# Routed tiles of an expert layer fetched by a transposing transfer, x1 kept as two planes of 16-bit halves

**Profile.** One profiled execution on the slowest core, in us unless ns is written; L12 is line 12 of the kernel. 1 busy time (PEld: TensorE's weight loads), 2 busy tenths in 40 slices (PEclk: granted clock), 3 DMA queues, 4 the chain that ended last, 5 costly groups with the idle time before them and its releaser, 6 DMA issues. The chain is left out here.

```text
span 2193.2 us, 43606 instructions
## 1 busy us (share of the span) xinstructions
PE 2119.0 (97%) x13137; PEld 1944.9 (89%) x13138; DVE 1451.3 (66%) x4594; ACT 1193.5 (54%) x3955; POOL 1360.8 (62%) x1956
## 2 busy tenths in 40 slices
PE   5799999999999999999999999898999999999997
PEld 3799999999999999999999999756899999999786
DVE  5688888888888888888888888756222222222675
ACT  2567667667667667667676666652233333333222
POOL 2697667667667677677667676516762025895671
PEclk9999999999999999999999999998999999999999
DMA  6600350000000000000000000046763234674561
GB/s 156 216 23 20 120 194 21 4 23 16 9 23 16 9 23 16 9 23 15 10 23 3 22 2 1 1 105 223 256 225 105 93 122 154 203 226 134 156 183 58
DMA packets 103163, 177.51 MB, mean 81 GB/s; under 512 B 18560, under 2 KB 57152, under 8 KB 102848
## 3 DMA queue, kind: packets, MB, share of 16 engines
q1 hardware_dynamic: 69360, 100.92, 15.0%
q10 hardware_dynamic: 23328, 40.73, 5.5%
q0 software_dynamic: 10288, 33.58, 4.7%
HBM read 108.06 MB, written 67.13 MB: 80 GB/s over the span
## 5 line engine op out<-in xcount | busy, mean ns | idle before, releaser
L1030 PE MATMUL bank<-whi,xT_lo 128*128 128x384 f32 x1024 | 366.9, 358 | 4.3 <-PEq L182 3.2
L1032 PE MATMUL bank<-whi,xT_hi 128*128 128x384 f32 x1024 | 345.5, 337 | 0.0
L1031 PE MATMUL bank<-wlo,xT_hi 128*128 128x384 f32 x1024 | 345.2, 337 | 0.0
L812 POOL TENSOR_TENSOR cross<-nat,rope_tables 128x128 f32<-128x128 f32 x256 | 111.5, 435 | 364.4 <-DVE nat L661 364.4
L738 ACT COPY probT<-bank 128x128 f32<-128x128 f32 (+3 forms) x256 | 109.2, 426 | 303.4 <-PE bank L573 303.2
L1924 DVE TENSOR_TENSOR shlo<-bank,shhi 128x256 fp32r<-128x256 f32 x76 | 32.3, 424 | 271.9 <-ACT shhi L1830 271.9
L674 DVE SCALAR_TENSOR_TENSOR prob<-taken,prob 128x32 f32<-128x32 f32 (+15 forms) x256 | 206.1, 805 | 0.9 <-ACT prob L749 0.8
L1030 PE MATMUL bank<-ring_hi,xslo 128*128 128x352 f32 x600 | 200.9, 335 | 1.4 <-DVE xslo L1918 1.4
L1030 PEld LDWEIGHTS bank<-whi,xT_lo 128*128 128x128 f32 x1024 | 193.5, 189 | 5.0 <-issue 3.5
L661 DVE TENSOR_TENSOR nat<-bank,bqk 128x256 f32<-128x256 f32 x256 | 108.8, 425 | 131.8 <-PE bank L1032 129.6
L1032 PE MATMUL bank<-ring_hi,xshi 128*128 128x352 f32 x600 | 194.5, 324 | 0.0
(11 more groups left out here) (291 smaller groups left out, 6351.1 us busy)
## 6 DMA issues: line engine op xcount, KB each, us to landing
slots_in<-zeros SPq DMA_DIRECT2D x41, 512.0 KB, 6.3
xslot<-slots_in ACTq DMA_DIRECT2D x76, 256.0 KB, 2.8
slots_out<-yslot ACTq DMA_DIRECT2D x76, 256.0 KB
staged<-in_wexp SPq DMA_DIRECT2D x32, 576.0 KB, 4.3
staged<-in_wexp SPq DMA_DIRECT2D x32, 512.0 KB, 3.8
wraw<-in_wh SPq DMA_DIRECT2D x16, 768.0 KB, 4.3
slots_out<-zeros SPq DMA_DIRECT2D x9, 512.0 KB, 6.4
acc<-in_x SPq DMA_DIRECT2D x4, 1024.0 KB, 12.2
```

What stands on the lines that cost most here:

```text
L812: pool.tensor_tensor(cross[:, :, :], nat[:, a.two, :, 0:2 * ROT], sin, ALU.mult).then_inc(s_mult, 1)
L1030: pe.matmul(out, wl_, xh_, start=first, stop=False)
L1031: pe.matmul(out, wh_, xl_, start=False, stop=False)
L1032: return pe.matmul(out, wh_, xh_, start=False, stop=last)
```

**Starting point.**

| what | us |
|---|---|
| median of 3 runs (2192.22 to 2197.03) | 2194.33 |
| the profiled execution's own time | 2195.05 |
| its span | 2193.2 |
| PE busy / DVE / ACT / POOL | 2119.0 / 1451.3 / 1193.5 / 1360.8 |
| PE busy in 1700 to 1900 (routed stage) | 200.00 |
| POOL busy in 1900 to 1950, and in 1950 to 2000 | 47.38, 48.96 |

**Reference program.**

```python
scores = jax.nn.sigmoid(xf @ gate_w.T)
...
_, idx = jax.lax.top_k(masked, TOPK)          # 4 of 16 experts, from 2 of 4 groups
w = jnp.take_along_axis(original_scores, idx, axis=1)
w = w / jnp.sum(w, axis=-1, keepdims=True)
...
h = jax.nn.silu(jnp.einsum('td,edh->teh', xf, w1)) * jnp.einsum('td,edh->teh', xf, w3)
y = jnp.einsum('teh,ehd,te->td', h, w2, cw)
z = jax.nn.silu(xf @ sw1) * (xf @ sw3) @ sw2
return (y + z).reshape(b, s, d)
...
x = _layernorm(x + ffn(x))                    # x is x1; DIM 512, INTER 352
```

**Change tried.** The rows of x1 are rearranged in SBUF by GpSimd: each fp32 row of 512 becomes 512 low halves, then 512 high halves (16-bit planes), each tile written into the place of the one treated before it (the first one into `xslot`, copied to the last free place at the end). The scatter sends such rows. The routed tile is then fetched by a transposing transfer of 16-bit elements, 256 rows of 512 halves, which lands in `xslot` as the turned fp32 tile. TensorE's `turn` is gone, and ScalarE and VectorE read `xslot` instead of the bank. The load is asked for by SyncE after the subtraction of the tile before; the expert weights from 3 to 15 are asked for by GpSimd, each quarter after GpSimd has split the next quarter of the expert before; SyncE asks for the shared weights between the last experts' loads. From expert 5 on GpSimd puts the tiles of `acc` back together, two per expert, before the late shared stage reads them.

```diff
+SPLIT_ORDER = list(range(4, NT)) + list(range(4))
...
+def planes_of(acc, apart, i):
+    return apart if i == 0 else acc[:, SPLIT_ORDER[i - 1], :]
+def left_over(acc):
+    return acc[:, SPLIT_ORDER[NT - 1], :]
+def halves_of(acc, i):
+    return acc[:, SPLIT_ORDER[i], :].bitcast(U16).rearrange("p (d h) -> p d h", h=2)
+def plane(acc, apart, i, h):
+    return planes_of(acc, apart, i).bitcast(U16)[:, h * HID:(h + 1) * HID]
+def load_turned(eng, x, xs, row):
+    rows = xs.bitcast(U16).rearrange("r (h d) -> (r h) d", h=2)
+    return eng.dma_start_transpose(x[:, :].bitcast(U16).rearrange("p (k t) -> p k t", k=KC), rows[bass.ds(row, 2 * P), :])
...
@@ front, SyncE and GpSimd
-                sp.dma_start(x[:, :], xs[P:2 * P, :]).then_inc(x_in, 16)
+                load_turned(sp, x, xs, 2 * P).then_inc(x_in, 16)
...
+                for i, n in enumerate(SPLIT_ORDER):
+                    pool.wait_ge(*((s_turned, (n // TPC + 1) * KC) if n >= TPC else (s_xt, KC)))
+                    if i:
+                        pool.wait_ge(s_split, 2 * i)
+                    for h in range(2):
+                        pool.tensor_copy(plane(acc, x[:, :], i, h), halves_of(acc, i)[:, :, h]).then_inc(s_split, 1)
+                pool.wait_ge(s_split, 2 * NT)
+                pool.tensor_copy(left_over(acc).bitcast(U16), x[:, :].bitcast(U16)).then_inc(s_split, 1)
                 for m in range(POOL_BLOCKS):
                     hidden(pool, m)
                     hidden_low(pool, m)
...
@@ routed_and_close, SyncE
+                def load(g):
+                    r = sp.snap(g * (2 * P))
+                    before = sp.snap(g - 1)
+                    picks = sp.value_load(needs[0:1, bass.ds(g, 1)], min_val=1, max_val=PICK)
+                    sp.wait_ge(s_xlo, before)
+                    sp.wait_ge(s_ready, picks)
+                    sp.wait_ge(s_ready, 1)
+                    load_turned(sp, x, xs, r).then_inc(x_in, 16)
...
+                load(2)
+                weights(2)
+                ends = (first_of(sp, E - 2), first_of(sp, E - 1), first_of(sp, E))
+                at = 3
+                for i, end in enumerate(ends):
+                    with sp.Fori(at, end + 1) as g:
+                        load(g)
+                    at = end + 1
+                    if i + 1 < len(ends):
+                        weights(E + i)
@@ GpSimd
+                def weights(f, q):
+                    pool.wait_ge(s_w, (f - 1) * QUARTERS + q + 1)
+                    pool.dma_start(staged[:, quarter(q)], t["wexp"][f, :, quarter(q)]).then_inc(pool_in[q], 16)
+                def rejoin(i):
+                    if i == NT - 1:
+                        pool.tensor_copy(chid[:, :].bitcast(U16), left_over(acc).bitcast(U16)).then_inc(s_back, 1)
+                    pool.wait_ge(s_back, 1 + 2 * (NT - 1 - i))
+                    for h in range(2):
+                        pool.tensor_copy(halves_of(acc, i)[:, :, h], plane(acc, chid[:, :], i, h)).then_inc(s_back, 1)
...
+                    if f > PICK:
+                        for i in range(NT - 1 - 2 * (f - PICK - 1), NT - 3 - 2 * (f - PICK - 1), -1):
+                            if i >= 0:
+                                rejoin(i)
...
+                        if q and f + 1 < E:
+                            weights(f + 1, q - 1)
+                    if f + 1 < E:
+                        weights(f + 1, QUARTERS - 1)
@@ TensorE
-                def turn(g):
-                    pe.wait_ge(x_in, g * 16)
-                    if not isinstance(g, int):
-                        pe.wait_ge(s_xlo, g - 1)
-                    for k in range(KC):
-                        mm = pe.transpose(b_xt[:, k * P:(k + 1) * P], x[:, k * P:(k + 1) * P], ident[:, :])
-                    mm.then_inc(s_xt, 1)
...
-                        turn(g + 1)
@@ ScalarE and VectorE
-                    act.wait_ge(s_xt, g)
-                    act.copy(xhi[:, :, :], b_xt[:, :].rearrange("p (k t) -> p k t", k=KC)).then_inc(s_xhi, 1)
-
-                def load(g):
...
-                    act.dma_start(x[:, :], xs[bass.ds(r, P), :]).then_inc(x_in, 16)
+                    act.wait_ge(x_in, g * 16)
+                    if not isinstance(g, int) or g > 1:
+                        act.wait_ge(s_u3, g - 1)
+                    act.copy(xhi[:, :, :], x[:, :].rearrange("p (k t) -> p k t", k=KC)).then_inc(s_xhi, 1)
...
-                    dve.tensor_tensor(xlo[:, :, :], b_xt[:, :].rearrange("p (k t) -> p k t", k=KC),
+                    dve.tensor_tensor(xlo[:, :, :], x[:, :].rearrange("p (k t) -> p k t", k=KC),
```

More of the change, by code:

```diff
@@ L12 @@
 U32 = mybir.dt.uint32
+U16 = mybir.dt.uint16
 ALU = mybir.AluOpType
@@ L942, in feed_forward @@
         x = sb("xslot", [P, HID])
+        s_split = sem("tiles_in_planes")
         ring_hi = sb("ring_hi", [P, RING, WCOLS], F32R)
@@ L950, in feed_forward @@
         front(nc, t, bank, acc, ident, xs, zeroed, slots, pick_w, tile_expert, first_tile, needs, raw, neghalf, x, x_in,
-              ring_hi, ring_lo, staged, s_piece, s_scat, s_ready, sb, sem)
+              ring_hi, ring_lo, staged, s_split, s_piece, s_scat, s_ready, sb, sem)
         routed_and_close(nc, t, bank, acc, ident, xs, ys, tile_expert, first_tile, needs, raw, x, x_in, slots, pick_w, mv,
-                         rstd, neghalf, stats, ring_hi, ring_lo, staged, s_piece, s_scat, s_ready, sb, sem)
+                         rstd, neghalf, stats, ring_hi, ring_lo, staged, s_split, s_piece, s_scat, s_ready, sb, sem)
 QUARTER_AT = (0, 1024, 2048, 3200, WCOLS)
@@ L1051, in scatter_pick @@
             wait_for(pool, s_scat[group % 2], 16 * SCAT * (group // 2))
-        pool.indirect_dma_start(xs[:, :], bass.IndirectOffsetOnAxis(ap=slots[:, n, k:k + 1], axis=0),
-                                acc[:, n, :], None, bounds_check=MAXT * P - 1,
+        pool.indirect_dma_start(xs.bitcast(I32)[:, :], bass.IndirectOffsetOnAxis(ap=slots[:, n, k:k + 1], axis=0),
+                                planes_of(acc, left_over(acc), SPLIT_ORDER.index(n)).bitcast(I32), None, bounds_check=MAXT * P - 1,
                                 oob_is_err=False).then_inc(s_scat[group % 2], 16)
@@ L1060, in front @@
 def front(nc, t, bank, acc, ident, xs, zeroed, slots, pick_w, tile_expert, first_tile, needs, raw, neghalf, x, x_in,
-          whi, wlo, staged, s_piece, s_scat, s_ready, sb, sem):
+          whi, wlo, staged, s_split, s_piece, s_scat, s_ready, sb, sem):
     NB = SHB
@@ L1369, in _ @@
                     hidden_low(pool, m)
+                pool.wait_ge(s_split, 2 * NT + 1)
                 pool.wait_ge(s_slots, 1)
@@ L1527, in routed_and_close @@
 def routed_and_close(nc, t, bank, acc, ident, xs, ys, tile_expert, first_tile, needs, raw, x, x_in, slots, pick_w, mv,
-                     rstd, neghalf, stats, whi, wlo, staged, s_piece, s_scat, s_ready, sb, sem):
+                     rstd, neghalf, stats, whi, wlo, staged, s_split, s_piece, s_scat, s_ready, sb, sem):
     NB = SHB
@@ L1548, in routed_and_close @@
         spare = sb("spare", [P, 2], F32, st)
-        st_in = [sem(f"staged_in{q}", st) for q in range(QUARTERS)]
+        st_in = [sem(f"staged_by_sync{q}", st) for q in range(QUARTERS)]
+        pool_in = [sem(f"staged_by_pool{q}", st) for q in range(QUARTERS)]
         y_out = sem("yslot_out", st)
-        s_hi, s_w, s_xt, s_u1, s_u3, s_ht, s_dn, s_xhi, s_silu, s_hhi, s_y, s_xlo, s_h, s_hlo = (
-            sem(n, st) for n in ("w_high", "w_ready", "m_xt", "m_up1", "m_up3", "m_ht", "m_down",
+        s_hi, s_w, s_u1, s_u3, s_ht, s_dn, s_xhi, s_silu, s_hhi, s_y, s_xlo, s_h, s_hlo = (
+            sem(n, st) for n in ("w_high", "w_ready", "m_up1", "m_up3", "m_ht", "m_down",
                                  "m_xhi", "m_silu", "m_hhi", "m_y", "m_xlo", "m_h", "m_hlo"))
-        b_xt, b_ht, b_u1, b_u3, b_dn = bank[0], bank[1], bank[2], bank[3], bank[4]
+        b_ht, b_u1, b_u3, b_dn = bank[1], bank[2], bank[3], bank[4]
         SHARED = E + NSH - 1
@@ L1571, in routed_and_close @@
         s_early = sem("early_added", st)
+        s_back = sem("tiles_rejoined", st)
         s_one_hi = sem("expert_one_high", st)
@@ L1597, in staged_in @@
         def staged_in(eng, f, q):
-            extra = sum(shared_count(t["wexp"], staged, s, q) - 1 for s in range(f - E + 1))
-            eng.wait_ge(st_in[q], 16 * (f - 1 + extra))
+            shared = sum(shared_count(t["wexp"], staged, s, q) for s in range(f - E + 1))
+            if 2 < f < E:
+                eng.wait_ge(pool_in[q], 16 * (f - 2))
+            else:
+                eng.wait_ge(st_in[q], 16 * (1 + shared))
         def flat(w):
@@ L1607, in _, with weights @@
             def _(sp):
-                for f in range(2, SHARED + 1):
+                def load(g):
[6 more added lines that the diff above has]
+                    load_turned(sp, x, xs, r).then_inc(x_in, 16)
+                def weights(f):
                     for q in range(QUARTERS):
@@ L1645, in _ @@
```

(22 more changed lines are left out.)

**Forecast.** TensorE was taken to bound the routed stage: of 27 us from the turns, about 9 to 12 us remain after GpSimd's delays, with 2 us allowed for splitting copies. The sum was given as -9 us: 2185 us, range 2170 to 2280 us.

**After the run.** Slower: a run takes 2.6% more time than it did.

The changed kernel takes 2251.63 us in the median of 4 runs (2245.43 to 2252.6), against 2193.27 us for the kernel before in the same comparison: the ratio is 1.0257 (95% interval 1.0241 to 1.0273). The forecast was 2185 us, so it was wrong in direction.

The account below looks back on a forecast made before the run.

Parts of the forecast that it names:

- The turns leave TensorE and 27 us are to be won: Routed stage: removing the four turns saves TensorE 0.36 us a tile, 27 us over 76 tiles, if nothing else limits.
- A transposing load of 3 to 5 us hides under the tile, up to 4.8 us: Routed stage's single buffer: load likelier 3 to 5 us than more; hidden under a 6.35 us tile up to 4.8 us.
- The rest of the loop is 1.6 us (cast, subtraction and issue): Single-buffer loop of the routed stage: landing time plus 1.6 us, from 1.35 us plus about 0.2 us to issue.
- a load of over 6.5 us as the strongest way to the slower side: Routed loop: landing after 6.5 us makes it 8.1 us against 6.71, 1.4 us over 76 tiles, about 2300 us.
- GpSimd delays experts 13 and 14 by 15 to 20 us, after a lead of about 28 us: Late experts: GpSimd's weight requests (5.1 us an expert) and copies (up to 3.6 us each) leave about 9 to 12 us.
- the bound of 0.9 us: GpSimd at experts 5 to 12: a copy of halves costs at most 0.9 us, from half of 14.9 us over 4224 columns.
- The splitting copies ahead cost 2 us: Ahead of the routed stage: the splitting copies fit mostly before GpSimd's first hidden block; 2 us allowed.

**Why the prediction was wrong.**

**Main cause.** A fetched tile lands in one buffer, and the next load may go out only after cast and subtraction of the tile before. While experts' weights are moved and split, this loop takes 7 to 11 us against the 6.25 us that TensorE needs, because the transposing load takes up to 7.5 us there and the subtraction, which now has both inputs in SBUF, up to 2.95 us. When the buffer was freed at once by a copy into a PSUM bank, which also takes the subtraction off two SBUF inputs, the kernel went from 2251.6 to 2202.5 us: 49 of the 58 us that the change had cost. This kernel is called the opened loop below.

**The turns leave TensorE and 27 us are to be won: right, and small.** The forecast took 0.36 us a tile, the distance of the four turns. An undisturbed tile went from 6.71 to 6.25 us, so 34.5 us over 75 steps. That gain is in the measured time, but the steps stand 92 us above 6.25 us in all, which buries it.

**A transposing load of 3 to 5 us hides under the tile, up to 4.8 us: this step failed.** The loop and its bound were set up rightly. The first load took 3.56 us, against 2.39 us for the plain one before. But the load was taken as one number, while it was 5.1 to 7.5 us where it met other transfers, mostly weights, and held the loop; 28 of 75 steps were above 7 us. The kernel before gives a warning of this that the forecast did not use: it counted the median of 2.8 us, while the range of the plain load there (minimum, median, maximum) was

```profile
DMA to landing us min/median/max: 2.4/2.8/7.4
```

A plain transfer in the same place, with all waits kept, gave 2209.7 us. The Trainium skill, Advanced Engine Details and Errata, "X-Bar Transpose (TRN2)", says that these transfers are as fast as regular ones. At 256 KB they are not here: with no weights on the way the plain load took 2.5 to 2.8 us and the transposing one, in the opened loop, 3.1 to 3.5 us, and the measurement decides.

**The rest of the loop is 1.6 us (cast, subtraction and issue): this failed too.** It was copied from a row of before in which the subtraction read PSUM and SBUF, and no term stood for what the move to SBUF could add. Undisturbed it held. But with both inputs in SBUF the subtraction waits for the subtraction or cast that GpSimd has under way, and took up to 2.95 us for 0.69 (88.8 us in all for 52.5). With its input moved to a PSUM bank and nothing else changed the kernel took 2212.3 us. The two faults do not add: either one mended gives 39 to 42 us back, both 49 us. The prediction named a load of over 6.5 us as the strongest way to the slower side, with 1.4 us a tile over all 76 tiles. That route was half right: loads of such length came, but only in the stretches with weights. What came is larger a tile (3.1 us above 6.25 us in the mean of the 28 long steps) and falls on a good third of them, so the kernel lost 58 us and not 106 us.

**GpSimd delays experts 13 and 14 by 15 to 20 us, after a lead of about 28 us: near in size, partly by luck, and hidden in the measured kernel.** A request cost 0.56 us and not the 1.27 us taken from an indirect one, and a copy of halves 0.73 us, under the bound of 0.9 us. So an expert with copies grew from 14.9 to 20.0 us in the opened loop, by 5.1 us and not by 8.7. TensorE still lost 17.4 us around tile 60, at expert 12, the last one with copies. By an estimate the lead was put too high as well: GpSimd ran without a gap from expert 8 to 12, and five times 5.1 us are 26 us, which a lead of 28 us would have covered. So costs and lead both seem to have been too large and to have cancelled; no run measures the lead itself. Without the rejoining copies the opened loop went from 2202.5 to 2194.7 us. In the measured kernel TensorE, held by the loop, waited at most 3.3 us at once for GpSimd's split weights. Two slips in the arithmetic change little: 15 to 20 us from 27 leave 7 to 12 us and not 9 to 12, and the split runs over 4352 columns and not 4224, which keeps the bound at 0.9 us.

**What SyncE does was not priced.** The diff shows the requests for expert 2's weights between the loads of tiles 2 and 3. The load waited for them at the queue and then behind their 2.2 MB. The first two steps stand 17.4 us above 6.25 us each; the kernel before took 18.1 us for them and the changed one 29.9 us, 11.8 us more. With the opened loop and these requests moved to GpSimd the kernel took 2192.6 us, 0.9989 (0.9979 to 0.9999) of before. So the whole idea, with the loop opened and the start put right, comes out about even: 34 us are won, and its steps stand 35 us above 6.25 us in all. Of these 17.5 us are at tile 60, where TensorE waits for GpSimd's weights, and 7.9 us at tiles 68 and 69, where a load goes out only after SyncE's 12.5 us of requests for the shared weights. No run takes those requests away, so the second share is read from the trace alone.

**The splitting copies ahead cost 2 us: right.** They ran until 1466.8 us. GpSimd's first hidden block then began at 1466.79 us in place of 1463.93, and the first routed result came 2.3 us later than before.

**What to carry to other kernels.**

Work that leaves the busiest engine for a transfer turns throughput into latency. Write down the loop from buffer free to buffer free, and price each link in the worst stretch (weights on the way, another engine at its SBUF work), not in the quiet one. When an operand moves from PSUM to SBUF, look for what GpSimd reads at that time. And when requests change queues, read the new queue's program in order: one wait in it holds every load behind it.

**What the runs showed of the hardware.**

- A VectorE subtraction of 128x512 with two SBUF inputs ended 0.55 us after the GpSimd subtraction or cast that it met under way (0.69 us alone, up to 3.15 us). With one input in PSUM it was 0.69 us in all tiles. It goes the other way too: in the changed kernel VectorE's subtraction began at 1640.29 us and took 0.70 us, and GpSimd's cast that began at 1640.40 us took 1.49 us in place of 1.03.
- A transposing transfer of 256 rows of 512 16-bit elements held SyncE's queue for 1.23 us, the plain one of the same 256 KB for 0.33 us (duration in ns, minimum, median and maximum):

```profile
L1072 SPq DMA_TRANSPOSE xslot<-slots_in x76: 1227/1229/1510, 1515.9 to 2078.5; - x76
```

```profile
L1071 SPq DMA_DIRECT2D xslot<-slots_in x76: 328/336/368, 1515.6 to 2036.3; - x76
```

- A plain request for 512 or 576 KB cost GpSimd 0.56 us, an indirect one for 128 rows 1.27 us with its gap.
- After TensorE's stall of 2.5 us ahead of 1657.49 us its 12 products came every 0.29 us for some 3.5 us (granted clock 0.51, so 1.2 GHz); at the 0.16 us of 2.4 GHz they would have taken about 1.5 us less, which is an estimate from these rows.
